# Second cross-attention: value products of two head pairs issued together at every fourth head

### Which function is being tuned?

```python
def _L1_xattn_ref(query, context, w_q, w_kv, w_out, b_out):
    q = query @ w_q
    kv = context @ w_kv
    k, v = jnp.split(kv, 2, axis=-1)
    # q, k, v: reshape(B, N, 16, 64).transpose(0, 2, 1, 3)
    ...
    scores = jnp.einsum('bhqd,bhkd->bhqk', q, k) * SCALE
    attn = jax.nn.softmax(scores, axis=-1)
    out = jnp.einsum('bhqk,bhkd->bhqd', attn, v)
    out = out.transpose(0, 2, 1, 3).reshape(B, NQ, INNER)
    return out @ w_out + b_out

x = x + _L0_xattn_ref(_layernorm(x), ctx_768, ctx_768, ...)
x = x + _L0_ffn_ref(_layernorm(x), ...)
x = x + _L1_xattn_ref(_layernorm(x), ctx_768, ...)
x = x + _L1_ffn_ref(_layernorm(x), ...)
```

### What does the change do?

The value products of an even and the following odd pair are issued together. Before, each even head had the product of one pair behind its scores; now heads 2, 6, 10 and 14 have those of two pairs, and heads 0, 4, 8 and 12 have none. The product of each even pair thereby moves one even head later; that of each odd pair stays at its head. No instruction is added or removed, and the order on the other engines is unchanged.

```diff
                         if h % 2 == 0 and (more or h + 4 < H1):
                             scores(*following(b, u, h + 4))
 
-                        if h % 2 == 0 and h >= 4:
-                            values(b, u, (h - 4) // 2)
-                        elif h % 2 == 0 and not (isinstance(b, int) and b == 0):
-                            values(b - 1, 1 - u, HPAIRS - 2 + h // 2)
+                        if h % 4 == 2 and h > 2:
+                            for j in range((h - 6) // 2, (h - 6) // 2 + 2):
+                                values(b, u, j)
+                        elif h == 2 and not (isinstance(b, int) and b == 0):
+                            for j in range(HPAIRS - 2, HPAIRS):
+                                values(b - 1, 1 - u, j)
                         if h == Y_AT and not (isinstance(b, int) and b == 0):
                             project(b - 1, 1 - u)
                         if more:
```

### What did one profiled run look like?

How to read it: one execution, slowest core, us unless ns; L and a number is a source line. 1 busy time by engine, 2 the same in 40 slices (tenths; PEclk the granted TensorE clock), 3 DMA queues, 4 the chain that set the end, 5 groups by cost and what they waited for, 6 DMA issues and landing times. The chain is left out here.

```text
span 1440.6 us, 34869 instructions
## 1 busy us (share of the span) xinstructions
PE 1231.8 (86%) x12272; PEld 935.1 (65%) x12273; DVE 980.1 (68%) x2223; ACT 791.5 (55%) x2052; POOL 270.1 (19%) x265
## 2 busy tenths in 40 slices
PE   2979678936897999995699999999999999976785
PEld 1746445626787888884467777777777777763565
DVE  5844374467885656665667777777777777846998
ACT  2566247634694544543355555555555555646885
POOL 0244315440550222232000000000000000000223
PEclk9989889975899999998799999999999999996897
DMA  7411211111686878876300000000000000000000
GB/s 227 121 37 44 81 35 40 46 34 38 190 261 226 258 219 249 260 243 160 110 1 12 12 12 11 11 11 11 11 11 11 11 11 0 1 1 0 1 26 26
DMA packets 56926, 110.58 MB, mean 77 GB/s; under 512 B 6074, under 2 KB 32836, under 8 KB 56468
## 3 DMA queue, kind: packets, MB, share of 16 engines
q1 hardware_dynamic: 50244, 100.88, 21.4%
q0 software_dynamic: 6576, 8.29, 3.4%
HBM read 48.96 MB, written 16.58 MB: 45 GB/s over the span
## 5 line engine op out<-in xcount | busy, mean ns | idle before, releaser
L2078 ACT ACTIVATE m_xn<-psum 125x336 f32<-125x336 f32 x256 | 116.2, 454 | 113.8 <-PE psum L1994 113.8
L2070 ACT ACTIVATE m_w_lo<-psum,a_max 112x375 f32<-112x375 f32 x256 | 148.4, 580 | 6.9 <-DVE a_max L2133 6.9
L1994 PEld LDWEIGHTS psum<-ident,m_w_lo 112*125 112x125 f32 x768 | 115.6, 191 | 39.4 <-DVE m_w_lo L2143 13.4
L1994 PE MATMUL psum<-ident,m_w_lo 112*125 112x112 f32 x768 | 132.3, 281 | 7.6 <-DVE m_w_lo L2143 5.6
L1608 ACT ACTIVATE m_xn<-psum,m_b 128x128 f32<-128x128 f32 x280 | 79.7, 370 | 94.3 <-PE psum L1535 91.5
L2133 DVE TENSOR_REDUCE a_max<-psum 112x2 f32<-112x750 f32 x128 | 119.0, 930 | 10.2 <-PE psum L1983 10.0
L2063 ACT ACTIVATE m_w_hi<-psum 128x375 f16<-128x375 f32 x128 | 62.7, 490 | 110.7 <-PE psum L1966 110.7
L2143 DVE TENSOR_SCALAR m_w_lo<-m_w_lo,a_recips 112x375 f32<-112x375 f32 x256 | 112.8, 442 | 5.0
L1909 POOL TENSOR_TENSOR a_base<-xs,a_bo 112x256 f32<-112x256 f32 x16 | 12.1, 758 | 529.1 <-DVE xs L2165 529.1
L2008 PE MATMUL psum<-m_xn,m_w_lo 125*64 125x112 f32 x1536 | 103.2, 270 | 6.3 <-DVE a_oT_lo L2153 4.5
L2008 PEld LDWEIGHTS psum<-m_xn,m_w_lo 125*64 125x64 f32 x1536 | 76.1, 138 | 43.2 <-issue 18.3
(11 more groups left out here) (294 smaller groups left out, 3434.9 us busy)
## 6 DMA issues: line engine op xcount, KB each, us to landing
m_raw<-m_w_in SPq DMA_DIRECT2D x64, 256.0 KB, 3.7
m_raw<-m_w_hi SPq DMA_DIRECT2D x18, 512.0 KB
m_raw<-m_w_lo SPq DMA_DIRECT2D x18, 512.0 KB
xT_hi<-m_w_hi SPq DMA_DIRECT2D x17, 512.0 KB, 3.0
xT_lo<-m_w_lo SPq DMA_DIRECT2D x17, 512.0 KB, 4.3
a0h_vb<-a_v SPq DMA_DIRECT2D x16, 421.9 KB
a0kv_ctx<-ctx_in SPq DMA_DIRECT2D x16, 375.0 KB, 7.4
a_ctx<-ctx_in SPq DMA_DIRECT2D x16, 375.0 KB, 3.0
```

The costliest lines, as they stand in the source:

```text
L1994: last = nc.tensor.transpose(ps_pt[:, t * NQ:(t + 1) * NQ], p[:, t * KW:(t + 1) * KW], g.ident[0:NQ, 0:NQ])
L2070: nc.scalar.activation(pf[h % P_BUFS][:, :], psum[0:NQ, h % 4, 0:NK], ACT.Exp, bias=neg_max[h // 2 % 4][:, h % 2:h % 2 + 1], accum_out=sum ...
L2078: nc.scalar.activation(pT[h % T_BUFS][:, :], ps_pt, ACT.Copy).then_inc(s["p_out"], 1)
```

### How fast was the old version?

| | |
|---|---|
| median of 3 runs | 1443.26 us (1440.84 to 1443.77) |
| profiled execution: its own time, its span | 1442.34 us, 1440.6 us |
| mean granted TensorE clock, share of full | 0.929 |
| PE busy | 1231.8 us (86%) |
| PEld busy | 935.1 us (65%) |
| DVE busy | 980.1 us (68%) |
| ACT busy | 791.5 us (55%) |
| POOL busy | 270.1 us (19%) |

### What was expected?

The prediction took TensorE to set the pace, so that the distance between its starts counts. Its terms, -8.7 for passages, -1.5 for copy waits and +1 for normalisations, gave about -9 us: 1434 us, range 1428 to 1443.

### Faster or slower?

Run time stayed within half a per cent, down by 0.2%.

| | before | after |
|---|---|---|
| median of 20 runs | 1444.35 us (1439.45 to 1448.16) | 1441.01 us (1437.63 to 1444.20) |
| ratio, 95% interval | | 0.998 (0.9971 to 0.9990) |
| profiled execution: time, span | 1442.34 us, 1440.6 us | 1441.09 us, 1439.4 us |
| PE busy | 1231.8 us | 1228.4 us |
| DVE busy | 980.1 us | 976.0 us |

The kernel became 3.3 us faster by the medians, a third of the 9 us that were forecast.

The account below looks back on a forecast made before the run.

Parts of the forecast that it names:

- pacemaker at full clock: Second attention: TensorE, busy 59.48 of 60 us at granted clock 1.00, sets the pace where the change acts.
- The passages between kinds of matmuls: Value groups on TensorE: leaving one costs 0.14 us, two in a row pay once; 62 passages saved, 8.7 us.
- The waits for the copies of the previous half: Ahead of value groups: pairs 0 and 4 come one even head later, VectorE's copy then done; at most 2.5, counted 1.5 us.
- The new waits for normalisations: Heads without values, 0.72 us shorter, leave VectorE less time before the next even head's transposes; now and then a wait, 1 us lost.
- The slack that the prediction worked out: Head 10, between the end of VectorE's normalisation and the transposes: 1.05 us becomes 0.33, should just hold.
- The strongest way to the other side: Normalisations late at every short head: 64 waits of 0.33 us, 21 us against 10 gained, 1454 us; chance of slower 0.11.

### Why was the prediction wrong?

The direction was right and the size was not: 9 us were forecast, 3.3 measured (ratio 0.998, 0.9971 to 0.9990).

**The main cause.** Fifteen of the sixteen batches were 8.4 us shorter together, 6.9 us of it by the change, and the last batch gave 5.3 us back (32.65 us before, 37.91 after), since TensorE's clock fell there. The last batch computes no pieces of a next one. In it the heads that lost their value products leave TensorE idle: it was busy for 2.94 us in the 5 us from 1260, and at 1264.1 us the granted clock went from 1.00 to 0.50, the lower of its two levels (1.2 GHz). In that stretch the same 24 value matmuls took 2.50 us where they had taken 1.37, and the chain of transposes, copies, exponentials and normalisations behind them waited. Up to its end the last batch had 17.0 us at the lower clock after the change and 6.8 before; 10.2 us more at half speed would lose up to 5.1 us if TensorE alone set the pace, an estimate that is near the 5.3 measured. The Trainium skill says in "TensorE: Matmul & The Clock Gate", section "What's actually happening", that a gate sets this clock by how busy the engine has recently been; the trace agrees, with 0.50 behind the stretch that was busy for 2.94 of 5 us. The busy time of one such stretch does not tell a fall by itself: in the old order the clock fell behind one of 3.14 us, and in the run with extra matmuls told below the batch ended without a fall after one of 3.06 us.

The runs show it from both sides. With the change in the last batch alone the kernel was 5.3 us slower than before (ratio 1.0037, 1.0022 to 1.0051). With the old order kept in the last batch alone it was 6.2 us faster (0.9950, 0.9935 to 0.9964). With the whole change, and four unused matmuls in each head of the last batch that had lost its value products, the clock stayed at 1.00, the last batch took 31.15 us and the kernel was 6.3 us faster than before (0.9947, 0.9926 to 0.9968). Extra work, with the order untouched, removed the loss, so it was mainly the clock. At head 12 of that batch the changed kernel was 5.15 us behind the old order; with the extra matmuls, and both at full clock, it was 1.15 us behind. Matmuls whose results nobody reads give nothing earlier at the same clock, so at most 1.15 us of it is the order's.

**The step that failed.** The prediction took TensorE as the pacemaker at full clock wherever the change acts, from a stretch in the middle (59.48 of 60 us busy). It had the second attention end at about 1260 us, but the last batch ran from 1261.94 to 1294.59 us in that trace. It knew that the last batch has no pieces, and used that only to count fewer passages. What the batch looks like without them, with TensorE busy for 3.14 to 4.37 us of 5 before the change and the clock already falling at 1285.8 us, stood in the trace of before and was not used.

**The passages between kinds of matmuls: right.** 0.14 us was forecast for each passage saved. Two single groups took 1.45 us and the double group takes 1.30, so 0.15. There are 59 in the first fifteen batches (the first batch has three, the others four each), together 9.0 us, against 8.7 forecast for 62. The Trainium skill says in "TensorEngine Tiling (Array Packing)", section "Key Properties", that a change of the tiling mode drains the engine; the 0.15 us fits that, but no run here shows the drain itself, or whether the price falls on entering the 64-column products or on leaving them.

**The waits for the copies of the previous half: size off.** 1.5 us was forecast in all, from 2.0 us of idle time of the matmuls in the list of waits over 400 us, with batches taken as 32 us long (they were 35.78). By the starts of the groups it was 0.23 or 0.14 us at head 4, in turn, and 0.24 at head 12, some 6.6 us over 15 batches. The same list had 7.8 us of waits of these groups' weight loads for the same copies, which the prediction did not count. The ends of matmuls are modelled, so the distances between starts are the better measure.

**The new waits for normalisations: size off, in the other direction.** 1 us was forecast. The slack that the prediction worked out, 0.33 us at head 10, came out at 0.32 and held. But the short head 4 was not looked at: there VectorE also writes the copy of the previous half and a low part, and TensorE now waits 0.39 us ahead of head 6's transposes, and 0.10 within head 14's, some 7.5 us in all. The fifteenth batch, where VectorE also writes low parts of the next layer's weights, has another 1.1 us of such waits. Together this more than cancels the line above. With pair 0 put back at head 4 the wait of 0.23 us there returned, that of 0.39 went, and a batch took 35.18 us against 35.26: what was saved at head 4 had been paid again at head 6. The strongest way to the other side that the prediction named, a wait of 0.33 us at every short head, thus came true fully at one of four and in part at another.

**The sum.** 9.0 us for passages and 6.6 for the copies, less 7.5 and 1.1 for normalisations, is 7.0 us. The traces show 8.4 up to the last batch, of which 1.5 lie in heads 0 and 1 of the first batch, where the change moves nothing and the lower clock ended earlier (3.3 us into the batch, 6.4 before). With the extra matmuls, where it ended 6.3 us into it, the same fifteen batches were 7.0 us shorter than before. So for fifteen batches the forecast of 9 us was some 2 us too large, and came that close partly because two terms that were both too small nearly cancelled. The last batch then took most of the rest: 6.9 less 5.3 is 1.6 us in this pair of traces, where the medians say 3.3 with an interval of 1.4 to 4.2.

Open: the runs show that the clock fell and that more work on TensorE held it, but not how much less filler would do, nor why it fell 8.6 us into the last batch in one profile and 10.2 us in another with the same order there.

### What carries over to other kernels?

When work on TensorE is regrouped, look at the last turn of the loop by itself: what fills the gaps in the middle is missing there, and a gap that costs nothing as a wait can cost the clock of what follows (here 5.3 us in one of sixteen turns, three quarters of the 6.9 us that the others had gained). Keep the old order in such a turn. And read TensorE's waits by the distances between starts, head by head: a wait that is taken away for a late engine can come back at that engine's next result, as it did here. Before a gain in two traces is put down to a change, look where the clock rose and fell in each: here 1.5 us of it lay in two heads that had not changed.

### What did the runs show of the hardware?

- The lower clock came without a long standstill: in the last batch after the change no idle gap of TensorE ahead of the fall at 1264.1 us is above 1.0 us in the trace, and it was busy for 3.99 and then 2.94 of two stretches of 5 us.
- The moment of the clock's rise differs between executions in work that is the same: heads 0 and 1 of the first batch took 6.49 us with 6.4 us of the lower clock and 5.01 us with 3.3 us of it.
- Extra matmuls made a stretch faster: with 16 of them, of 112 x 375, the last batch took 31.15 us against 37.91, and less than the 32.65 of the kernel before, whose own clock fell for 6.8 us near the end of that batch.
